# The largest value over 128 partitions taken by two TensorE transposes instead of a GpSimd all-reduce, with the next stage's matrices loaded one per tile

### What does this kernel compute?

```python
def _act_fake_quant(x, clip_factor):
    scale = sigmoid(clip_factor) * max(abs(x)) / 127          # one number for the whole tensor
    return clip(round(x / scale), -128, 127) * scale
def _weight_fake_quant(w):
    scale = max(abs(w), axis=1, keepdims=True) / 127          # one number for each row
    return clip(round(w / scale), -128, 127) * scale
# h = silu(fq(x) @ fq(w_gate).T) * (fq(x) @ fq(w_up).T);  y = layernorm(x + fq(h) @ fq(w_down).T)
```

### What was edited?

Both maxima now go by TensorE. `top` (128 x 1) is transposed into a row of PSUM, VectorE reduces the row to one value and copies it 128 times, and a second transpose puts it back on 128 partitions, where VectorE reads it from PSUM. The transposes are set between the turns of the weight blocks: in ffnh ahead of blocks 1 and 4, in ffns ahead of blocks 0 and 3. The row in ffns holds bank 7, so the down blocks turn through six banks instead of seven. In ffnd, the matrices of the next stage are issued one each at the ends of steps 2 to 5, the vectors at the end of step 8. The long-lived tiles of `RoundedWeights` are allocated without the helper whose end is a barrier.

```diff
 class RoundedWeights:
-        m = Memory(nc, ctx, "rounded")        # and m.sbuf(...) for each tile
+        def tile(name, shape, dt=F32):
+            return ctx.enter_context(nc.sbuf_tensor(f"rounded_{name}", shape, dt))
 # ffnh
-                    pool.wait_ge(topped, 1)
-                    pool.partition_all_reduce(top_all[:], top[:], P, bass.bass_isa.ReduceOp.max).then_inc(topped, 1)
                     def x_scales():
                         dve.tensor_reduce(top[:], tops[:], AX, ALU.max).then_inc(topped, 1)
-                        dve.wait_ge(topped, 2)
+                        dve.wait_ge(top_turned, 1)
+                        c.link(dve.tensor_reduce(top_row[:, P:P + 1], banks[0:1, 7, 0:P], AX, ALU.max))
+                        dve.tensor_copy(top_row[:, 0:P], top_row[:, P:P + 1].to_broadcast([1, P])).then_inc(topped, 1)
+                        dve.wait_ge(top_turned, 2)
                         dve.wait_ge(clip_done, 1)
-                        c.link(dve.scalar_tensor_tensor(x_scale[:], top_all[:], 1.0 / QMAX, clip[:, 0:1], ALU.mult, ALU.mult))
+                        c.link(dve.scalar_tensor_tensor(x_scale[:], banks[:, 7, P:P + 1], 1.0 / QMAX, clip[:, 0:1], ALU.mult, ALU.mult))
+                        dve.sem_inc(topped, 1)
                     def turn_weights():
                         for g, (k, b) in enumerate(BLOCKS):
+                            if g == 1:
+                                pe.wait_ge(topped, 1)
+                                pe.transpose(banks[0:1, 7, 0:P], top[:], ident[:]).then_inc(top_turned, 1)
+                            if g == 4:
+                                pe.wait_ge(topped, 2)
+                                pe.transpose(banks[:, 7, P:P + 1], top_row[:, 0:P], ident[0:1, 0:1]).then_inc(top_turned, 1)
+                            if g == 7:
+                                pe.wait_ge(topped, 3)
 # ffns: the same on h's maximum
+                    pe.wait_ge(chain, 1)
+                    pe.transpose(banks[0:1, 7, 0:P], top[:], ident[:]).then_inc(top_turned, 1)
                     for i in range(IB):
-                        bank = 1 + i % 7
-                        if i >= 7:
-                            pe.wait_ge(kept, i - 6)
+                        bank = 1 + i % 6
+                        if i == 3:
+                            pe.wait_ge(chain, 3)
+                            pe.transpose(banks[:, 7, P:P + 1], top_row[:, 0:P], ident[0:1, 0:1]).then_inc(top_turned, 1)
+                        if i >= 6:
+                            pe.wait_ge(kept, i - 5)
 # ffnd, SyncE, at the end of each step
-                        if isinstance(n.index, int) and n.index == 1:
-                            decay.load(sp, decay_here)
+                        if isinstance(n.index, int) and 2 <= n.index < 6:
+                            decay.load_matrix(sp, n.index - 2, decay_here)
+                        if isinstance(n.index, int) and n.index == FSTEPS:
+                            decay.load_vectors(sp, decay_here)
```

More of the change, by code:

```diff
@@ L1516, in __init__ @@
     def __init__(self, nc, ctx, w):
-        m = Memory(nc, ctx, "rounded")
+        def tile(name, shape, dt=F32):
+            return ctx.enter_context(nc.sbuf_tensor(f"rounded_{name}", shape, dt))
         self.w = w
[L1519 to L1525, removed]
+        self.whole = {k: tile(f"whole_{k}", [P, IB, D], BF16) for k in ("gate", "up")}
+        self.scale = {k: tile(f"{k}_scale", [P, IB]) for k in ("gate", "up")}
+        self.ident = tile("ident", [P, P])
+        self.identb = tile("identb", [P, P], BF16)
+        self.clip = tile("clip", [P, 2])
+        self.tops = tile("tops", [P, S // P])
+        self.xT = tile("xT", [P, KB * FCOLS])
 def quantised_feed_forward(nc, x_in, xT_in, weights, consts, h_dram, x_out, xT_out, later, decay):
@@ L1566, in quantised_feed_forward @@
             scale_down, inv_down = sb2("scale_down", [P, KB]), sb2("inv_down", [P, KB])
-            tops, top, top_all = later.tops, sb2("top", [P, 1]), sb2("top_all", [P, 1])
+            tops, top, top_row = later.tops, sb2("top", [P, 1]), sb2("top_row", [1, P + 1])
             x_scale, x_inv = sb2("x_scale", [P, 1]), sb2("x_inv", [P, 1])
@@ L1573, in quantised_feed_forward @@
             down_here = sem2("down_here")
-            clip_done, chain, topped, ready, scales_done = (sem2(k) for k in ("clip_done", "chain", "topped", "ready", "scales_done"))
+            clip_done, chain, topped, top_turned, ready, scales_done = (sem2(k) for k in ("clip_done", "chain", "topped", "top_turned", "ready", "scales_done"))
             w_turned = sem2("w_turned")
@@ L1784, in quantised_feed_forward @@
             m2 = Memory(nc, ctx2, "ffns")
-            top, top_all = m2.sbuf("top", [P, 1]), m2.sbuf("top_all", [P, 1])
-            chain, reduced, turned, kept = m2.sem("chain"), m2.sem("reduced"), m2.sem("turned"), m2.sem("kept")
+            top, top_row = m2.sbuf("top", [P, 1]), m2.sbuf("top_row", [1, P + 1])
+            chain, top_turned, turned, kept = m2.sem("chain"), m2.sem("top_turned"), m2.sem("turned"), m2.sem("kept")
             with nc.Block() as block:
@@ L1790, in _ @@
                     dve.tensor_reduce(top[:], h_tops[:].rearrange("p s i -> p (s i)"), AX, ALU.max).then_inc(chain, 1)
-                    dve.wait_ge(reduced, 1)
-                    dve.scalar_tensor_tensor(h_scale[:], top_all[:], 1.0 / QMAX, clip[:, 1:2], ALU.mult, ALU.mult).then_inc(chain, 1)
+                    dve.wait_ge(top_turned, 1)
+                    dve.tensor_reduce(top_row[:, P:P + 1], banks[0:1, 7, 0:P], AX, ALU.max).then_inc(chain, 1)
                     dve.wait_ge(chain, 2)
+                    dve.tensor_copy(top_row[:, 0:P], top_row[:, P:P + 1].to_broadcast([1, P])).then_inc(chain, 1)
+                    dve.wait_ge(top_turned, 2)
+                    dve.scalar_tensor_tensor(h_scale[:], banks[:, 7, P:P + 1], 1.0 / QMAX, clip[:, 1:2], ALU.mult, ALU.mult).then_inc(chain, 1)
+                    dve.wait_ge(chain, 4)
                     dve.reciprocal(h_inv[:], h_scale[:]).then_inc(chain, 1)
@@ L1796, in _ @@
                     dve.tensor_scalar(down_scale[:], banks[:, 0], h_scale[:], None, ALU.mult).then_inc(chain, 1)
[L1798 to L1801, removed]
                 @block.tensor
@@ L1820, in _ @@
                         act.wait_ge(turned, i + 2)
-                        act.activation(downT[:, i, :], banks[:, 1 + i % 7, 0:4 * P // 2].bitcast(BF16), ACT.Copy).then_inc(kept, 1)
+                        act.activation(downT[:, i, :], banks[:, 1 + i % 6, 0:4 * P // 2].bitcast(BF16), ACT.Copy).then_inc(kept, 1)
         decay.reserve()
@@ L2031, in reserve, with load_matrix, load_vectors @@
         self.LOADS = 3 + 2 + 4 + 1
-    def load(self, sp, here_):
+    def load_matrix(self, sp, i, here_):
+        k = ("wkT", "wvT", "wrT", "woT")[i]
+        sp.dma_start(self.mats[k][:], self.w[k].rearrange("(k p) n -> p k n", p=P)).then_inc(here_, 16)
+    def load_vectors(self, sp, here_):
         w = self.w
@@ L2039, in load @@
             sp.dma_start(self.first[:], w["first"].rearrange("(k p) -> p k", p=P)).then_inc(here_, 16)
-        for k in ("wkT", "wvT", "wrT", "woT"):
-            sp.dma_start(self.mats[k][:], w[k].rearrange("(k p) n -> p k n", p=P)).then_inc(here_, 16)
     def load_first_columns(self, sp, xT, here_):
```

### What does the profiler show before the change?

How to read it: one execution, slowest core, us unless ns; L and a number is a source line. 1 busy time by engine, 2 the same in 40 slices (tenths; PEclk the granted TensorE clock), 3 DMA queues, 4 the chain that set the end, 5 groups by cost and what they waited for, 6 DMA issues and landing times. The chain is left out here.

```text
span 2940.3 us, 85155 instructions
## 1 busy us (share of the span) xinstructions
PE 2571.4 (87%) x35310; PEld 1821.1 (62%) x35332; DVE 2263.1 (77%) x4052; ACT 1418.3 (48%) x2549; POOL 475.2 (16%) x662
## 2 busy tenths in 40 slices
PE   7788888898887679999999986987599998988998
PEld 6666666676665446777676753443376776665665
DVE  3899998999999417888888774978678777871787
ACT  6667666766774102333232223544365565551454
POOL 2233223322332100000000000005400000000122
PEclk9899999999997689999999998999899999998999
DMA  2001101111101140121221024519931211112342
GB/s 85 25 11 33 54 32 40 32 48 38 40 32 40 37 182 29 51 69 54 72 65 58 30 68 154 181 67 351 295 120 58 86 58 58 61 54 93 117 128 79
DMA packets 172715, 234.23 MB, mean 80 GB/s; under 512 B 17858, under 2 KB 94018, under 8 KB 171332
## 3 DMA queue, kind: packets, MB, share of 16 engines
q1 hardware_dynamic: 172356, 229.01, 23.6%
HBM read 136.18 MB, written 92.80 MB: 78 GB/s over the span
## 5 line engine op out<-in xcount | busy, mean ns | idle before, releaser
L718 ACT ACTIVATE delta_product<-delta_line,delta_conv_w 128x256 f32<-128x256 f32 x576 | 247.3, 498 | 0.2
L1273 PE MATMUL ctxatt_banks<-ctxatt_xT,ctxatt_wq 128*128 128x256 f32 x1024 | 233.0, 381 | 2.9 <-ACT ctxatt_qT L1349 2.1
L1312 PE MATMUL ctxatt_banks<-ctxatt_wo,ctxatt_oT 128*128 128x512 f32 x512 | 228.1, 598 | 4.9 <-DVE ctxatt_norm_y L1424 4.9
L1273 PEld LDWEIGHTS ctxatt_banks<-ctxatt_xT,ctxatt_wq 128*128 128x128 f32 x1024 | 190.1, 191 | 28.6 <-ACT ctxatt_qT L1349 3.3
L944 DVE TENSOR_TENSOR delta_squares<-delta_t_sys 128x30 f32<-128x30 f32 (+14 forms) x480 | 187.5, 391 | 12.9
L947 DVE TENSOR_TENSOR delta_t_sys<-delta_t_sys,delta_squares 128x30 f32<-128x30 f32 (+14 forms) x480 | 159.3, 332 | 16.6
L1312 PEld LDWEIGHTS ctxatt_banks<-ctxatt_wo,ctxatt_oT 128*128 128x128 f32 x512 | 95.3, 191 | 115.2 <-issue 108.7
L455 POOL TENSOR_TENSOR delta_product<-delta_product 128x1024 f32<-128x1024 f32 x48 | 126.6, 2638 | 238.3 <-ACT delta_product L718 238.3
L2226 PE MATMUL wkv_banks<-decay_woT,wkv_oT 128*128 128x512 f32 x256 | 132.8, 679 | 35.4 <-DVE wkv_oT L2426 35.4
L1359 ACT ACTIVATE ctxatt_probsT<-ctxatt_banks 128x512 f32<-128x512 f32 x128 | 69.5, 594 | 188.8 <-PE ctxatt_banks L1294 188.7
L1349 ACT ACTIVATE ctxatt_qT<-ctxatt_banks 128x512 f32<-128x512 f32 x64 | 38.2, 597 | 226.8 <-PE ctxatt_banks L1273 226.8
(11 more groups left out here) (346 smaller groups left out, 6261.4 us busy)
## 6 DMA issues: line engine op xcount, KB each, us to landing
h<-ffn_hid SPq DMA_DIRECT2D x66, 256.0 KB, 2.1
ffn_hid<-h SPq DMA_DIRECT2D x6, 1536.0 KB
delta_xT<-xT SPq DMA_DIRECT2D x16, 512.0 KB, 5.2
delta_x<-x SPq DMA_DIRECT2D x16, 512.0 KB, 3.7
xT<-delta_newT SPq DMA_DIRECT2D x16, 512.0 KB, 2.9
x<-delta_new SPq DMA_DIRECT2D x16, 512.0 KB, 4.0
ctxatt_xT<-xT SPq DMA_DIRECT2D x16, 512.0 KB, 4.7
ctxatt_x<-x SPq DMA_DIRECT2D x16, 512.0 KB, 4.8
```

The lines of the kernel that those rows point to most:

```text
L718: made = act.activation(slot(n, i)[:, j - 1, g].rearrange("p (b t) -> p b t", b=B), line[:, i, g, :, j:j + P], ACT.Copy, scale=conv_w[:, i ...
L1273: mm = pe.matmul(b_q[:, i * B * P:(i + 1) * B * P], wq[:, k, pair * P:(pair + 1) * P], xT_sb[:, n.parity, k], start=k == 0, stop=k == KB - 1)
L1312: mm = pe.matmul(b_o[:], oT[:, b, k, :], wo[:, k, :], start=k == 0, stop=k == PAIRS - 1)
```

### What were the times without the change?

| | |
|---|---|
| time, median of 3 (lowest to highest) | 2945.38 us (2942.61 to 2945.44) |
| profiled execution: time, span | 2942.35 us, 2940.3 us |
| TensorE busy, share of the span | 2571.4 us, 87% |
| VectorE busy | 2263.1 us, 77% |
| ScalarE busy | 1418.3 us, 48% |
| GpSimd busy | 475.2 us, 16% |
| granted TensorE clock, mean | 0.947 |
| feed-forward stage in the trace | 1793.2 to 2128.5 us |

### What did the forecast say?

Limits were taken as the wait for x's scale at ffnh's head, then the DMA engines in ffnd. 7 us from the head plus 3 from ffnd made 10 us less, 2935.5 us, between 2929.5 and 2940.5.

### What happened to the run time?

The edit hardly moved the run time (-0.30%).

The changed kernel took 2935.70 us (median of 20 runs, 2923.91 to 2941.99); the kernel before, run beside it, 2945.41 us (20 runs, 2935.76 to 2950.81). The ratio is 0.9970, 95% interval 0.9961 to 0.9979, so 6.2 to 11.5 us less. The profiled execution took 2923.91 us with a span of 2922.2 us. That is 18.1 us under the span of before, but 10.2 us of it lie outside the changed stage: it already begins 6.4 us sooner (1786.76 against 1793.16 us), and the stages behind it are 3.8 us shorter.

A forecast was written before the change was run, and what follows sets the result against it.

The forecast's parts named there:

- about 7 us go: Head of ffnh: two transposes and three small VectorE instructions, 2.5 to 3 us, replace VectorE's 9.64 us wait for GpSimd's maximum.
- TensorE would no longer stand still for banks: ffnh behind the scale of x: scaling, rounding and copies of turned blocks move up with the scale; no separate gain counted.
- nothing is won, 0.3 us lost: ffns: ScalarE's 11 copies of 5.49 us end the block, not the maximum; the transpose ahead of block 0 costs about 0.3 us.
- the queue starts its heavy work 2.6 us sooner, and that is what I count: ffnd: third tile of h issued at about 1987, not 1992.64; matrices only move within the full DMA queue; about 3 us gained.
- the vectors move into a pause near the end: ffnd: the five vectors, on SyncE from 1984.38 to 1989.74 before, go into a late pause; no cost counted there.
- 7 + 3: Whole kernel: 7 us from ffnh's head plus 3 us from ffnd's loads, 10 us less.
- the 0.3 us credited to it: Barrier left out: returns about as much as the added transpose in ffns costs, about 0.3 us.
- The rival: ffnd: matrices lengthen later waits for h by 10.9 us, eating the 7 us; about 2945 us; within 0.2% given 0.16.

### Why was the prediction right in its sum, and how its parts fared?

The main cause of the measured gain (2945.41 to 2935.70 us, ratio 0.9970) is the head of the feed-forward stage's first block (ffnh), the stretch from its begin to the first gate matmul: VectorE no longer stands 9.64 us until GpSimd has the maximum over the partitions. The reduction itself took 0.38 us of them. Before it GpSimd stood 9.14 us behind a pair of configuration instructions, on nothing else that the profile shows ("issue"). Before:

```profile
L1615 POOLq MODIFY_POOL_CONFIG  x2: 12/12/12, 1793.4 to 1793.5; - x2
1802.61 0.38 POOL L1615 PARTITION_ALL_REDUCE ffnh_top_all<-ffnh_top  x1 [9.14 <-issue]
```

With the transposes alone and the loads left as they were the kernel took 7.1 us less than before (2.9 to 11.2); with the loads alone moved it took 2.1 us less, not clear of noise (6.5 less to 2.1 more); and with both maxima kept on GpSimd, but one idle all-reduce run in GpSimd's pause ahead of the block, it took 7.4 us less (3.2 to 11.2). So TensorE is not needed for the gain: what had to go from the critical path was the wait behind the configuration pair.

**The head: "about 7 us go".** Right in mechanism, somewhat small: 18.29 us to the first gate matmul became 9.92, that is 8.4 us less. 7.5 of them are the earlier scale: two transposes, a reduction, a copy and the waits between them brought it at 2.35 us, where I had counted 2.5 to 3. The other 0.86 us lies behind the scale, where I counted nothing: from the scale to the first gate matmul it took 8.43 us before and 7.57 after. The prediction said that TensorE would no longer stand still for banks, but priced the blocks turned afterwards as unchanged. Before, TensorE had been idle for 8.5 us and turned them at a granted clock of 0.56, mostly the lower level of 1.2 GHz, the four transposes of a block taking 0.63 us in most rows; in the changed kernel it hardly stopped, and had 0.93, mostly 2.4 GHz, and 0.39 us. Windows of those stretches (the columns are the engines' busy time, then the granted clock, the DMA share and GB/s), first of before, then of after:

```profile
1805.30:1810.70 5.40, 5.32 (x52) 5.14 (x52) 3.95 (x10) 4.84 (x8) 0.00 (x0) 0.56 0.52 182
```

```profile
1791.50:1795.00 3.50, 3.40 (x52) 3.11 (x52) 3.48 (x11) 3.50 (x6) 0.00 (x0) 0.93 1.01 425
```

The other traces bear this out, with some spread. From the scale to the first gate matmul it took 8.77 us with the all-reduce once long before (granted clock 0.56 in that stretch) and 7.88 with the loads alone moved (0.66), both with the wait for GpSimd as before; in all four traces with the transposes at the head it took 7.57 or 7.58 (0.79 to 0.81). So this term is 0.3 to 1.2 us, and shorter where the clock was higher.

**The reason for the wait.** The prediction took VectorE's 9.64 us as given and did not ask what GpSimd did in them. I read GpSimd's 9.1 us as a load of code: the wait comes whenever an all-reduce follows tensor-tensor operations, and not when it follows an all-reduce. A run with one more all-reduce long before, at the start of the context attention, gained nothing (1.0004): the tensor-tensor operations in between brought their own code back. The Trainium skill, "GPSIMD Engine Reference", section 2.1 (Instruction dispatch), says that the first call to a freshly loaded kernel pays about 6 us. The two loads beside quiet or half busy DMA engines agree, at 5.8 and 6.0 us; the one that stood on the path, beside loads that kept the DMA engines 0.91 busy, took 9.1.

**The block that finds h's scale (ffns): "nothing is won, 0.3 us lost".** Right in kind. 8.58 us became 8.89; over all traces, 7.6 to 8.6 us with GpSimd behind the first all-reduce and 8.8 to 8.9 with the transposes, so nearer 0.7 us lost. Putting the all-reduce back there alone left 8.68 us, since its load of code (6.0 us) ends before ScalarE's copies.

**The order of the loads in the third block (ffnd): "the queue starts its heavy work 2.6 us sooner, and that is what I count".** The early start is real, but in the traces most of it does not reach the block's end. The first heavy load goes out 2.3 us sooner (5.0 us into ffnd, not 7.3), and the third tile is scaled 3.7 us sooner (22.8 us into ffnd against 26.5). Over the traces VectorE's waits for h, the hidden values, come to 11.1 to 14.4 us with the old order (four traces) and 8.7 to 9.1 with the new (three), and the last normalisation starts 2.3 us sooner (means 131.5 and 129.2 us). What failed is the step "the vectors move into a pause near the end". SyncE had a pause of about 8 us there, but the five vectors, which had taken it 5.3 us near ffnd's begin, took 11.8 (2078.69 to 2090.44). The stores of the seventh tile, ready at 2086.82, waited for SyncE until 2090.56, against 0.1 us before; and ScalarE's copies of the last tile then waited for such a late store, where before they waited only for TensorE. First of before, then of after:

```profile
2115.27 0.60 ACT L1980 ACTIVATE ffnd_newT<-ffn_banks 128x512 f32<-128x512 f32 x1 [5.54 <-PE ffn_banks L1999]
```

```profile
2101.04 2.47 ACT L1998 ACTIVATE ffnd_newT<-ffn_banks 128x512 f32<-128x512 f32 x4 [6.04 <-DMA xT<-ffnd_newT]
```

All four traces with the vectors in the eighth step show this wait, and none of the four with the old order. From the start of the last normalisation to ffnd's end it took 16.5 to 17.5 us with the old order, and 16.9, 19.3 and 20.2 with the new. So of the 2.3 us about 0.6 are left at the end (means of ffnd 148.6 and 148.1 us), less than the spread of 4 us between traces. Part of the longer end, behind the issue of the last store, stays unexplained. Taking the matrices out of the tiles altogether took the waits down to 1.5 us, and ffnd still grew to 153.5 us, since the matrices then stood ahead of the last stores.

**The sum.** By the traces, 8.1 us less in the first block (180.7 to 172.6), 0.7 more in the second and some 0.5 less in the third make 7.9 us, inside the measured 6.2 to 11.5. Read so, the forecast 7 + 3 came near 9.7 by luck, because one term was small and one large. The times of the two halves, 7.1 and 2.1 us less, are no proof of that: their intervals also hold 7 and 3. What the barrier left out is worth was not tried alone. It stood behind the last stores of ffnd, and from the issue of the last one to the next block it took 10.3 to 13.2 us with it and 10.7 to 13.2 without, so nothing of the 0.3 us credited to it is seen. The rival, a loss of 10.9 us in the later waits that eats the gain, did not come: the last two waits for h went from 7.6 to 8.8 us in this pair of traces, but were 10.0 to 10.6 in the three other traces of the old order.

### What carries over to other kernels?

When an engine waits for a GpSimd instruction, look at what GpSimd did in the wait. If it stood on "issue" behind a pair of configuration instructions, as here for 9.1 us, the instruction itself (0.38 us) is not the price, and the wait can be put into a pause of GpSimd (here an idle call of the same kind behind the last other work) as well as avoided by another engine. A warm-up far ahead was worth nothing here, because another kind of GpSimd work came in between. Loads moved within a busy DMA queue are worth only what reaches the end of the block: here some 4 us less of waiting left about 0.6 us. Small strided loads were no cheap filling for a pause: five vectors of 2 KB held SyncE for 11.8 us in a pause of 8.

### What did the runs show of the hardware that was not expected?

- A pair of configuration instructions stands where GpSimd goes from tensor-tensor operations to the all-reduce over partitions, and where it goes back: at 1793.4 and 1982.5 us in the kernel before, and at 1054.0, 1064.4 and 1797.5 with one more all-reduce at the start of the context attention. Memsets do not cause one: with an idle all-reduce run just ahead of the block, four memsets stood between it and the next all-reduce, which followed without a pair. The queue runs the pair before it waits for the instruction's data: in ffnd it ran at 1982.5, 13 us before the first tensor-tensor operation had its operands (1995.79), so no wait for a load of code is seen there.
- The wait behind the pair was 5.8 to 6.0 us beside DMA engines 0.54 busy or idle, and 9.1 to 10.0 us (in four places of three traces) beside DMA engines about 0.9 busy. That the traffic is the reason is argued from these traces; a run with one place and two loads of traffic was not made.
- Five vectors of 2 KB each held the SyncE queue for 5.3 to 5.9 us near ffnd's begin (four traces) and for 11.8 to 12.3 us in its eighth step (four traces). The DMA engines were about as busy in both stretches (0.85 before and 0.85 after), so their busy share is not what tells the two apart; that transfers issued earlier were still ahead of the vectors in the eighth step is a guess that no run tested.
